# The 128x1024 tiles of normalised x are transposed by crossbar DMAs and no longer by TensorE

## The chip, the cores and the metric

The kernel runs on one core of a Trainium2 chip. The metric is the device time of one execution in microseconds (us). The kernel before was run three times: median 1556.03 us, lowest 1554.16, highest 1560.27.

A core has five engines with an instruction stream each: TensorE (PE in the profile; its weight loads are PEld), VectorE (DVE), ScalarE (ACT), GpSimd (POOL) and SyncE (SP), which here issues every DMA. They wait for each other on semaphores only.

## The reference

The input x is [2, 2048, 1024] in float32. With LN for a layer norm over the last axis without weights (eps 1e-5):

```python
xn = LN(x)
energy = einsum('bit,bjt->bij', xn, xn)                   # 2048 x 2048 for each batch
attention = softmax(max_j(energy) - energy)               # so the smallest energy weighs most
x1 = x + LN(gamma * einsum('bij,bjt->bit', attention, xn) + xn)
x2 = LN(x1)
y  = x2 @ weight.T + bias + lora(x2)                       # weight 1024 x 1024, rank-16 adapter of the batch
out = x1 + LN(y)
```

The adapter of each batch is chosen by `lora_start_indices`; the kernel adds it to the weight once for each batch.

## The kernel before

A batch of 2048 rows is 16 tiles of 128 rows (NT = 16), and the 1024 columns are 8 pieces of 128 (NK = 8). The exactness of float32 products is kept by splitting each operand into a high and a low fp16 part and adding three products (high by high, high by low, low by high): `product` at L377 to L381.

Each batch has two stages.

**The energy stage.** Energy is symmetric, so row tile j is multiplied with tiles 0 to j only: `energy_row(j)` at L405 does (j + 1) x 8 x 3 matmuls' worth of 128 columns. Both operands of these products are transposed x tiles in fp16, held in `region` under the name `xt` (tile, part, piece, column). A tile t comes to be like this:

- SP loads it into one of two buffers `x_in` (L307 to L311), DVE takes its mean and variance (`stats_x`, L601), POOL turns these into scale and bias (`norm_x`, L1102), ACT writes the normalised tile in float32 into one of two buffers `xs` (L909 to L915).
- ACT casts it to fp16, `x_high` (L917), and POOL takes the rest, `x_low` (L1106). These two are row-major and are the right operands of the attention product later.
- PE transposes the float32 tile in `xs` piece by piece into PSUM (`transpose_x`, L383, eight matmuls with the identity). ACT casts the PSUM tile to the high part of `xt` (`split_xt`, L921), DVE subtracts to get the low part (`split_xt`, L607).

The order of PE's work is written out by hand in the list `order` (L64 to L68): transpose of tile 4, energy row 3, transpose of tile 5, energy row 4, transpose of tile 6, and so on. DVE and ACT walk the same list: at each "T" ACT and DVE do the split of that tile, and DVE the statistics of the tile two further on; at each "E" DVE moves the energy blocks from PSUM to SBUF (`keep_energy`, L619). Ahead of the loop over batches tiles 0 to 3 and energy rows 0 to 2 of batch 0 are done.

**The attention and feed-forward stage.** For each of 16 row tiles: minimum, exponentials, transposes of the exponentials, the attention product (`attend`, L501), two layer norms, transpose of x2, the product with the weight (`feed_forward`, L538), the last layer norm, the residual, and the store from the one buffer `y`.

**The seam between the batches.** The end of batch 0 is interwoven with the start of batch 1: loads, statistics, norms, transposes and energy rows 0 to 2 of batch 1 stand between the last steps of batch 0 (L571 to L583 on PE, L874 to L904 on DVE, L1053 to L1076 on ACT, L1151 to L1167 on POOL, L356 to L369 on SP). The stores of row tiles 14 and 15 are on SP there, and `evacuate_y(15, 0)` (L812), which overwrites `y`, waits until the store of tile 14 has landed.

Memory is shared tightly: `region` holds `xt` in the energy stage, and in the second stage the split exponentials (tiles 1 and 2), `att` (tile 3), the weight (tiles 4 to 11), `x2t` (12), `y` (13) and `x1` (14 and 15) in the same places. So tile 3 of `xt` can be written only after the last transpose of x2 has read `att`, and tile 4 only after the last `feed_forward` of the batch before has read the weight.

## Time and profile before

| | |
|---|---|
| median of three runs | 1556.03 us |
| span of the profiled execution | 1555.3 us |
| PE busy | 97% |
| PEld, DVE, ACT, POOL busy | 49%, 46%, 29%, 22% |
| DMA | 61.15 MB, mean 39 GB/s |

The profiled execution's span is 0.7 us below the median of the runs; the page gives no other time of it, so the span is the base of the sums and 0.7 us is added at the end. The span runs from the first to the last recorded event. "Busy" of PE adds matmuls whose ends are modelled, so a busy PE says that it always had work, not that it ran at its peak. The granted clock is full (1.00, 2.4 GHz) in all of the stretches read.

### The profile page before, as it was taken

The numbers are of one execution on the slowest core, as the hardware profiler recorded it, in microseconds if no ns is written. First come the engines' busy times: TensorE is split into PE (matmuls) and PEld (weight loads), VectorE is DVE, ScalarE is ACT, GpSimd is POOL, SyncE is SP. The second block draws the span as 40 slices with busy tenths as digits, with TensorE's granted clock in tenths as the row PEclk, the third lists the DMA queues.
The fourth block names the chain that finished last, engine by engine and source line by source line (L and its number), as shares of the span: only waits on it lengthen the run. The fifth ranks groups of instructions, "written<-read, shape, count | busy, mean of one in ns | idle before, by whom it ended". The sixth has DMA issues, their size and how long they took to land.

```text
span 1555.3 us, 19562 instructions
## 1 busy us (share of the span) xinstructions
PE 1511.1 (97%) x7716; PEld 764.0 (49%) x7716; DVE 709.6 (46%) x1212; ACT 456.3 (29%) x492; POOL 340.8 (22%) x486
## 2 busy tenths in 40 slices
PE   6999989999999999999999999999999999999996
PEld 4554544444444545444555554444445545445543
DVE  5422276655544443333553223765545444433323
ACT  5312023333323323222443111232332322223321
POOL 4322001221221221222442110012222212221221
PEclk9999999999999999999999999999999999999999
DMA  4110022010000010001131000310000110000010
GB/s 127 57 39 15 0 71 70 0 55 28 28 28 27 28 55 28 28 28 54 55 111 55 28 1 1 100 41 28 28 28 27 36 47 27 28 27 28 28 55 28
DMA packets 19825, 61.15 MB, mean 39 GB/s; under 512 B 5168, under 2 KB 5168, under 8 KB 19728
## 3 DMA queue, kind: packets, MB, share of 16 engines
q1 hardware_dynamic: 19728, 59.84, 11.4%
q8 instruction: 63, 1.03, 0.3%
q14 instruction: 34, 0.28, 0.1%
HBM read 43.06 MB, written 16.78 MB: 38 GB/s over the span
## 4 chain that ended last, share of the span: by engine, by line
PE 90%; DVE 5%; issue 2%; ACT 1%; POOL 1%; DMA 1%; DVEq 0%; POOLq 0%; ACTq 0%; SPq 0%
PE ps_b L380 41%; PE ps_a L380 21%; PE ps_c L380 21%; PE ps_a L489 2%; PE ps_c L535 2%; PE ps_c L445 1%; DVE bn L593 1%; PE ps_b L390 1%; DVE region L772 1%; PE ps_c L390 1%; DMA energy<-in_L_attn_x 1%; DVE col_min L690 1%; PE ps_a L498 1%; DVE energy L753 0%; DVE region L742 0%
## 5 line engine op out<-in xcount | busy, mean ns | idle before, releaser
L380 PE MATMUL ps_b<-x_high,region 128*128 128x512 f16 x2048 | 634.7, 380 | 2.5 <-DVE region L794 2.5
L380 PE MATMUL ps_b<-x_low,region 128*128 128x512 f16 x1024 | 388.9, 380 | 0.0
L380 PE MATMUL ps_c<-region 128*128 128x512 f16 (+1 forms) x1632 | 366.3, 381 | 7.4 <-DVE region L764 5.0
L380 PE MATMUL ps_a<-region 128*128 128x512 f16 (+3 forms) x1920 | 359.8, 348 | 1.5 <-DVE region L609 1.5
L380 PEld LDWEIGHTS ps_b<-x_high,region 128*128 128x128 f16 x2048 | 201.6, 98 | 245.3 <-issue 17.3
L380 PEld LDWEIGHTS ps_a<-region 128*128 128x128 f16 x1920 | 181.4, 99 | 171.3 <-DVE region L609 1.8
L1094 POOL TENSOR_SCALAR veps<-mv 128x1 f32<-128x1 f32 x128 | 24.4, 190 | 1065.5 <-DVE mv L599 1061.6
L380 PEld LDWEIGHTS ps_c<-region 128*128 128x128 f16 (+1 forms) x1632 | 157.3, 98 | 194.4 <-issue 6.2
L593 DVE BATCH_NORM_STATS2 bn<-region 128x6 f32<-128x512 f32 x192 | 123.7, 685 | 71.1 <-POOL region L1138 68.8
L380 PEld LDWEIGHTS ps_b<-x_low,region 128*128 128x128 f16 x1024 | 100.3, 98 | 107.6 <-issue 0.3
L617 DVE TENSOR_SCALAR_CACHE_REDUCE energy<-ps_a 128x512 f32<-128x512 f32 (+2 forms) x80 | 48.8, 609 | 192.3 <-PE ps_a L380 192.3
L794 DVE SCALAR_TENSOR_TENSOR region<-ps_b,coef,region 128x1024 f32<-128x1024 f32 x32 | 41.1, 1284 | 182.1 <-PE ps_b L380 182.1
L1018 ACT ACTIVATE region<-region,ln_nb,ln_r 128x1024 f32<-128x1024 f32 x32 | 39.8, 1242 | 176.5 <-POOL ln_nb L1100 176.5
L1013 ACT ACTIVATE region<-region,ln_nb,ln_r 128x1024 f32<-128x1024 f32 x32 | 39.7, 1240 | 167.9 <-POOL ln_nb L1100 167.9
L1130 POOL TENSOR_TENSOR region<-region 128x1024 f32<-128x1024 f32 x30 | 70.7, 2356 | 40.8 <-ACT region L1018 40.8
L1138 POOL TENSOR_TENSOR region<-region 128x1024 f32<-128x1024 f32 x30 | 70.4, 2346 | 40.7 <-ACT region L1009 40.7
L953 ACT ACTIVATE energy<-energy,ebias 128x128 f32<-128x128 f32 (+15 forms) x32 | 38.4, 1201 | 125.5 <-DVE ebias L707 125.5
L1108 POOL TENSOR_TENSOR x_low<-energy,x_high 128x1024 f16<-128x1024 f32 x32 | 68.1, 2129 | 28.2 <-ACT x_high L919 28.0
L996 ACT ACTIVATE region<-region,x_nb,x_r 128x1024 f32<-128x1024 f32 x32 | 39.7, 1239 | 112.3 <-DMA region<-in_L_attn_x 111.9
L742 DVE TENSOR_TENSOR region<-ps_a,region 128x1024 f16<-128x1024 f32 (+7 forms) x46 | 42.6, 926 | 55.3 <-ACT region L977 55.3
L1009 ACT ACTIVATE region<-region,ln_nb,ln_r 128x1024 f32<-128x1024 f32 x32 | 39.7, 1240 | 94.6 <-POOL ln_nb L1100 94.6
L977 ACT ACTIVATE region<-ps_a 128x1024 f16<-128x1024 f32 (+7 forms) x46 | 36.6, 796 | 97.2 <-PE ps_a L489 94.9
(104 smaller groups left out, 1132.1 us busy)
## 6 DMA issues: line engine op xcount, KB each, us to landing
energy<-in_L_attn_x SPq DMA_DIRECT2D x32, 512.0 KB, 3.3
region<-in_L_attn_x SPq DMA_DIRECT2D x32, 512.0 KB, 4.2
out_x<-region SPq DMA_DIRECT2D x32, 512.0 KB, 2.9
region<-in_L_ffn_weight SPq DMA_DIRECT2D x16, 512.0 KB, 3.5
bias_b<-in_L_ffn_bias SPq DMA_DIRECT2D x1, 512.0 KB, 6.5
region<-in_L_ffn_lora_A SPq DMA_DIRECT2D x2, 192.0 KB, 3.1
b_raw<-in_L_ffn_lora_B SPq DMA_DIRECT2D x3, 64.0 KB, 3.8
starts_i<-L_ffn_lora_start_indices SPq DMA_DIRECT2D x1, 0.8 KB, 6.4
```

What stands on the lines that cost most here:

```text
L380: mm = nc.tensor.matmul(ps, left[u], right[v], start=first and n == 0, stop=last and n == 2)
L593: part_stats = nc.vector.bn_stats(bn[:, kind, c, :], rows[:, c * BANK:(c + 1) * BANK])
L617: nc.vector.tensor_scalar(flat[:, place * P:(place + n) * P], ps_a[:, (done % 4) * BANK:(done % 4) * BANK + n * P], 1.0, None, ALU.mult, A ...
L742: low = nc.vector.tensor_tensor(pt[:, 1, p0:p0 + n, :], source, pt[:, 0, p0:p0 + n, :], ALU.subtract)
L794: nc.vector.scalar_tensor_tensor(att, ps_b[:, :], coef[:, i % 2:i % 2 + 1], att, ALU.mult, ALU.add)\
L996: nc.scalar.activation(att, x1[:, i % 2, :], ACT.Identity, bias=x_nb[:, i:i + 1], scale=x_r[:, i:i + 1])\
L1009: nc.scalar.activation(att, att, ACT.Identity, bias=ln_nb[:, 0:1], scale=ln_r[:, 0:1]).then_inc(n_done, 1)
L1013: nc.scalar.activation(att, x1[:, i % 2, :], ACT.Identity, bias=ln_nb[:, 1:2], scale=ln_r[:, 1:2])\
L1018: nc.scalar.activation(y, y, ACT.Identity, bias=ln_nb[:, 2:3], scale=ln_r[:, 2:3]).then_inc(yn_done, 1)
L1108: nc.gpsimd.tensor_tensor(x_low[:, t, :], xs[t % 2], x_high[:, t, :], ALU.subtract).then_inc(xl_done, 1)
L1130: nc.gpsimd.tensor_tensor(y, x1[:, i % 2, :], y, ALU.add).then_inc(out_ready, 1)
L1138: nc.gpsimd.tensor_tensor(x1[:, i % 2, :], x1[:, i % 2, :], att, ALU.add).then_inc(x1_done, 1)
```

## The change

The PE transposes of x, ACT's and DVE's `split_xt` and their semaphores go away. `x_high` and `x_low` become one tensor `x_hl` (tile, part, column) of the same size. For each tile SP issues two `dma_start_transpose`, one from the high part as soon as ACT has cast it, one from the low part as soon as POOL has subtracted it; each moves 128 x 1024 fp16 (256 KB) from SBUF to SBUF and writes the eight transposed pieces into `xt`. Four semaphores `xt_dma` take their completions, 2 x 16 for each tile, and before tile t's pair the DMA queue of SP waits for the pair of tile t - 4.

`order` now runs three tiles ahead of the energy rows and not two; since PE does only its "E" entries, the list now sets the place of `stats_x` on DVE and of `norm_x` and `high_x` on ACT. The waits that protect shared memory (`y_evac` for tile 4, `out_dma` for tile 13, `x2t_t` for tile 3 of batch 1) are on SP. On the seam PE does energy rows 0, 1 and 2 of batch 1 in the places shown below, ACT casts tiles 0 and 1 earlier, POOL subtracts tile 0 earlier, and SP's loads of tiles 4 and 5 stand between the transposes. The attention product and everything behind it are unchanged.

```diff
--- before.py
+++ after.py
@@ -61,11 +61,11 @@
     HEAD = 4
-    order = [("T", HEAD)]
+    order = [("T", HEAD), ("T", HEAD + 1)]
     for j in range(HEAD - 1, NT):
         order.append(("E", j))
-        if j + 2 < NT:
-            order.append(("T", j + 2))
+        if j + 3 < NT:
+            order.append(("T", j + 3))
     x_tiles = x.rearrange("b (t p) d -> (b t) p d", p=P)
     out_tiles = out.rearrange("b (t p) d -> (b t) p d", p=P)
...
@@ -310,20 +304,43 @@
                 sp.dma_start(x_in[t % 2], x_tiles[bass.ds(b * NT + t, 1), :, :].rearrange("a p d -> (a p) d"))\
                   .then_inc(x_dma[t % 4], DMA)
+            def transpose_x(t, at):
+                sp.wait_ge(xh_done, at(xh_done, t + 1))
+                if t >= 4:
+                    sp.nop(nofuse=True)
+                    sp.wait_ge(xt_dma[t % 4], at(xt_dma[t % 4], 2 * DMA * (t // 4)))
+                sp.nop(nofuse=True)
+                sp.dma_start_transpose(xt[:, t, 0, :, :], x_hl[:, t, 0, :]).then_inc(xt_dma[t % 4], DMA)
+                sp.wait_ge(xl_done, at(xl_done, t + 1))
+                sp.nop(nofuse=True)
+                sp.dma_start_transpose(xt[:, t, 1, :, :], x_hl[:, t, 1, :]).then_inc(xt_dma[t % 4], DMA)
+
             for t in range(HEAD):
                 sp.dma_start(x_first[t], x_tiles[t]).then_inc(x_dma[t % 4], DMA)
+            load_x(HEAD, 0, counts(0), buffers=4)
+            transpose_x(0, counts(0))
+            load_x(HEAD + 1, 0, counts(0), buffers=4)
+            transpose_x(1, counts(0))
             sp.dma_start(starts_i[:, :], starts.rearrange("(a n) -> a n", a=1).to_broadcast([KR, NSTART])).then_inc(const_dma, DMA)
             sp.dma_start(gamma_b[:, :], gamma.rearrange("(a n) -> a n", a=1).to_broadcast([P, 1])).then_inc(const_dma, DMA)
             sp.dma_start(bias_b[:, :], bias.rearrange("(a n) -> a n", a=1).to_broadcast([P, D])).then_inc(const_dma, DMA)
-            for t in range(HEAD, HEAD + 2):
-                load_x(t, 0, counts(0), buffers=4)
+            transpose_x(2, counts(0))
             for a in range(NA):
                 sp.dma_start(b_raw[:, :, a * R:(a + 1) * R], lora_b[a].rearrange("(t p) r -> p t r", p=P)).then_inc(b_dma, DMA)
+            transpose_x(3, counts(0))
             with sp.Fori(0, NB) as b:
                 at = counts(b)
-                for t in range(HEAD + 2, NT):
-                    load_x(t, b, at)
+                for t in range(HEAD, NT):
+                    if t + 2 < NT:
+                        load_x(t + 2, b, at)
+                    if t == HEAD:
+                        sp.wait_ge(y_evac, at(y_evac, 0))
+                        sp.nop(nofuse=True)
+                    if t == NT - 3:
+                        sp.wait_ge(out_dma, at(out_dma, 0))
+                        sp.nop(nofuse=True)
+                    transpose_x(t, at)
                 sp.wait_ge(e_ps, at(e_ps, ECHUNKS))
                 sp.dma_start(a_mat, lora_a.rearrange("a r d -> (a r) d")).then_inc(a_dma, DMA)
@@ -362,10 +379,15 @@
                 with sp.If(b < LAST):
                     for t in range(2, HEAD):
                         load_x(t, LAST, counts(LAST))
+                    transpose_x(0, counts(LAST))
+                    load_x(HEAD, LAST, counts(LAST))
+                    transpose_x(1, counts(LAST))
+                    load_x(HEAD + 1, LAST, counts(LAST))
+                    transpose_x(2, counts(LAST))
+                    sp.wait_ge(x2t_t, at(x2t_t, NT))
+                    sp.nop(nofuse=True)
+                    transpose_x(3, counts(LAST))
                 store(NT - 2)
-                with sp.If(b < LAST):
-                    for t in range(HEAD, HEAD + 2):
-                        load_x(t, LAST, counts(LAST))
                 store(NT - 1)
             sp.wait_ge(out_dma, NB * per_batch[out_dma] + 1)
@@ -379,16 +401,6 @@
                 for n, (u, v) in enumerate(((0, 0), (0, 1), (1, 0))):
                     mm = nc.tensor.matmul(ps, left[u], right[v], start=first and n == 0, stop=last and n == 2)
                 return mm
-
-            def transpose_x(t, at):
-                pe.wait_ge(xs_done, at(xs_done, t + 1))
-                if t == HEAD:
-                    pe.wait_ge(y_evac, at(y_evac, 0))
-                elif t >= 2:
-                    pe.wait_ge(xtl_done, at(xtl_done, t - 1))
-                for k in range(NK):
-                    tr = nc.tensor.transpose(ps_xt[t][:, k * P:(k + 1) * P], xs[t % 2][:, k * P:(k + 1) * P], ident[:, :])
-                tr.then_inc(xt_t, 1)
             def energy_chunk(j, c, at, beside=None):
                 n, done = min(4, j + 1 - 4 * c), chunk_number(j, c)
@@ -404,17 +416,12 @@
             def energy_row(j, at):
-                pe.wait_ge(xtl_done, at(xtl_done, HEAD if j == 2 else j + 1))
+                pe.wait_ge(xt_dma[j % 4], at(xt_dma[j % 4], 2 * DMA * (j // 4 + 1)))
                 for c in range(chunks(j)):
                     energy_chunk(j, c, at)
-            transpose_x(0, counts(0))
-            transpose_x(1, counts(0))
-            transpose_x(2, counts(0))
-            energy_row(0, counts(0))
-            transpose_x(3, counts(0))
-            energy_row(1, counts(0))
-            energy_row(2, counts(0))
+            for j in range(HEAD - 1):
+                energy_row(j, counts(0))
             with pe.Fori(0, NB) as b:
                 at = counts(b)
...
@@ -569,17 +574,12 @@
                         feed_forward(i - 1)
                 with pe.If(b < LAST):
-                    pe.wait_ge(att_evac, at(att_evac, NT))
-                    transpose_x(0, counts(LAST))
-                    transpose_x(1, counts(LAST))
+                    energy_row(0, counts(LAST))
                 transpose_x2(NT - 1)
                 with pe.If(b < LAST):
-                    transpose_x(2, counts(LAST))
-                    energy_row(0, counts(LAST))
+                    energy_row(1, counts(LAST))
                 feed_forward(NT - 1)
                 with pe.If(b < LAST):
-                    transpose_x(3, counts(LAST))
-                    energy_row(1, counts(LAST))
                     energy_row(2, counts(LAST))
...
@@ -669,12 +659,10 @@
             with dve.Fori(0, NB) as b:
                 at = counts(b)
                 for kind, n in order[:-1]:
-                    if kind == "T":
-                        split_xt(n, at)
-                        if n + 2 < NT:
-                            stats_x(n + 2, at)
-                    else:
+                    if kind == "E":
                         keep_energy(n, at)
+                    elif n + 2 < NT:
+                        stats_x(n + 2, at)
                 dve.wait_ge(e_kept, at(e_kept, ECHUNKS - 4))
@@ -882,23 +870,18 @@
                 stats_x1(NT - 1)
                 measure_y(NT - 2)
                 with dve.If(b < LAST):
-                    split_xt(0, counts(LAST))
                     stats_x(3, counts(LAST))
                 split_x2(NT - 1)
                 with dve.If(b < LAST):
                     keep_energy(0, counts(LAST))
-                    split_xt(1, counts(LAST))
-                    split_xt(2, counts(LAST))
                     stats_x(4, counts(LAST))
+                    keep_energy(1, counts(LAST))
+                    stats_x(HEAD + 1, counts(LAST))
                 evacuate_y(NT - 1, 0)
                 stats_y(NT - 1, [0])
                 evacuate_y(NT - 1, 1)
-                with dve.If(b < LAST):
-                    split_xt(3, counts(LAST))
                 stats_y(NT - 1, [1])
                 with dve.If(b < LAST):
-                    stats_x(HEAD + 1, counts(LAST))
-                    keep_energy(1, counts(LAST))
                     keep_energy(2, counts(LAST))
                 dve.wait_ge(yn_done, at(yn_done, NT))
                 nc.vector.tensor_tensor(y, x1[:, (NT - 1) % 2, :], y, ALU.add).then_inc(out_ready, 1)
@@ -909,21 +892,13 @@
             def norm_x(t, at, rows=None):
                 act.wait_ge(x_norm, at(x_norm, t + 1))
                 if t >= 2:
-                    act.wait_ge(xt_t, at(xt_t, t - 1))
                     act.wait_ge(xl_done, at(xl_done, t - 1))
                 nc.scalar.activation(xs[t % 2], x_in[t % 2] if rows is None else rows, ACT.Identity, bias=x_nb[:, t:t + 1], scale=x_r[:, t:t + 1])\
                   .then_inc(xs_done, 1)
             def high_x(t, at):
                 act.wait_ge(xs_done, at(xs_done, t + 1))
-                nc.scalar.activation(x_high[:, t, :], xs[t % 2], ACT.Copy).then_inc(xh_done, 1)
-
-            def split_xt(t, at):
-                act.wait_ge(xt_t, at(xt_t, t + 1))
-                if t == NT - 3:
-                    act.wait_ge(out_dma, at(out_dma, 0))
-                nc.scalar.activation(xt[:, t, 0, :, :].rearrange("p k n -> p (k n)"), ps_xt[t][:, :], ACT.Copy)\
-                  .then_inc(xth_done, 1)
+                nc.scalar.activation(x_hl[:, t, 0, :], xs[t % 2], ACT.Copy).then_inc(xh_done, 1)
             act.wait_ge(const_ready, 2)
             nc.scalar.activation(esum[:, 0:1], neg_half[:, :], ACT.Exp)
...
@@ -1053,24 +1026,21 @@
                 with act.If(b < LAST):
                     norm_x(0, counts(LAST))
                     norm_x(1, counts(LAST))
-                norm_attended(NT - 1)
                 with act.If(b < LAST):
                     act.wait_ge(pv_half, at(pv_half, 2 * NT))
                     high_x(0, counts(LAST))
+                    high_x(1, counts(LAST))
+                norm_attended(NT - 1)
+                with act.If(b < LAST):
+                    norm_x(2, counts(LAST))
                 norm_x1(NT - 1)
                 with act.If(b < LAST):
-                    high_x(1, counts(LAST))
-                    split_xt(0, counts(LAST))
-                    norm_x(2, counts(LAST))
+                    high_x(2, counts(LAST))
+                    norm_x(3, counts(LAST))
                 split_x2(NT - 1)
                 norm_y(NT - 2)
                 with act.If(b < LAST):
-                    split_xt(1, counts(LAST))
-                    high_x(2, counts(LAST))
-                    norm_x(3, counts(LAST))
-                    split_xt(2, counts(LAST))
                     high_x(3, counts(LAST))
-                    split_xt(3, counts(LAST))
                     norm_x(4, counts(LAST))
                     high_x(4, counts(LAST))
                 norm_y(NT - 1)
@@ -1105,7 +1075,7 @@
             def low_x(t, at):
                 pool.wait_ge(xh_done, at(xh_done, t + 1))
-                nc.gpsimd.tensor_tensor(x_low[:, t, :], xs[t % 2], x_high[:, t, :], ALU.subtract).then_inc(xl_done, 1)
+                nc.gpsimd.tensor_tensor(x_hl[:, t, 1, :], xs[t % 2], x_hl[:, t, 0, :], ALU.subtract).then_inc(xl_done, 1)
             for t in range(3):
                 norm_x(t, counts(0))
@@ -1153,10 +1123,10 @@
                     norm_x(1, counts(LAST))
                 residual(NT - 1)
                 with pool.If(b < LAST):
+                    low_x(0, counts(LAST))
                     norm_x(2, counts(LAST))
                 norm_residual(NT - 1)
                 with pool.If(b < LAST):
-                    low_x(0, counts(LAST))
                     low_x(1, counts(LAST))
                     norm_x(3, counts(LAST))
                 finish_y(NT - 2)
```

Left out: semaphores and their counts, `xt_dma` for `xtl_done` in two waits of PE, `split_xt` of DVE.

**SP at the start of the program.** Names are out<-in; `energy` holds the buffers `x_in` and `xs`, `region` holds `xt`. Before:

```order
L314 DMA energy<-in_L_attn_x 128x1024 x4
L315 DMA starts_i<-in_L_ffn_lora_start_indices 48x4
L316 DMA gamma_b<-in_L_attn_gamma 128x1
L317 DMA bias_b<-in_L_ffn_bias 128x1024
L310 DMA energy<-in_L_attn_x 128x1024 x2
L321 DMA b_raw<-in_L_ffn_lora_B 128x8x16 x3
```

Now, behind the four first loads:

```order
L304 DMA energy<-in_L_attn_x 128x1024
L313 DMA_TRANSPOSE region<-x_hl 128x8x128
L316 DMA_TRANSPOSE region<-x_hl 128x8x128
L304 DMA energy<-in_L_attn_x 128x1024
L313 DMA_TRANSPOSE region<-x_hl 128x8x128
L316 DMA_TRANSPOSE region<-x_hl 128x8x128
L324 DMA starts_i<-in_L_ffn_lora_start_indices 48x4
L325 DMA gamma_b<-in_L_attn_gamma 128x1
L326 DMA bias_b<-in_L_ffn_bias 128x1024
L313 DMA_TRANSPOSE region<-x_hl 128x8x128
L316 DMA_TRANSPOSE region<-x_hl 128x8x128
L329 DMA b_raw<-in_L_ffn_lora_B 128x8x16 x3
```

The pair of tile 3 follows behind these. The constants and the adapter's loads now stand between the pairs of tiles 1, 2 and 3.

**SP on the seam.** From the loads of tiles 2 and 3 of batch 1 to the stores of row tiles 14 and 15. Before:

```order
L310 DMA energy<-in_L_attn_x 128x1024 [waits xs_done] x2
L362 UNCONDITIONAL_BRANCH
L344 DMA out_x<-region 128x1024 [waits out_ready]
L366 COMPARE_AND_BRANCH
L310 DMA energy<-in_L_attn_x 128x1024 [waits xs_done] x2
L366 UNCONDITIONAL_BRANCH
L343 REGISTER_ALU
L344 DMA out_x<-region 128x1024 [waits out_ready]
```

Now, behind the loads of tiles 2 and 3 (L313 the high part, L316 the low part, L304 the loads of tiles 4 and 5):

```order
L313 DMA_TRANSPOSE region<-x_hl 128x8x128
L316 DMA_TRANSPOSE region<-x_hl 128x8x128
L304 DMA energy<-in_L_attn_x 128x1024
L313 DMA_TRANSPOSE region<-x_hl 128x8x128
L316 DMA_TRANSPOSE region<-x_hl 128x8x128
L304 DMA energy<-in_L_attn_x 128x1024
L313 DMA_TRANSPOSE region<-x_hl 128x8x128
L316 DMA_TRANSPOSE region<-x_hl 128x8x128
L313 DMA_TRANSPOSE region<-x_hl 128x8x128
L316 DMA_TRANSPOSE region<-x_hl 128x8x128
L379 UNCONDITIONAL_BRANCH
L361 DMA out_x<-region 128x1024 x2
```

The store of row tile 14 now stands behind four pairs of transposes, and the pair of tile 4 behind the store of row tile 15.

**PE on the seam.** From behind `feed_forward(14)`. `ps_a` takes the energy, `ps_c` the last feed-forward. Before:

```order
L390 MATMUL ps_b<-ident,energy 128x128 x8
L390 MATMUL ps_a<-ident,energy 128x128 x8
L571 UNCONDITIONAL_BRANCH
L535 MATMUL ps_c<-ident,region 128x128 x8
L576 COMPARE_AND_BRANCH
L390 MATMUL ps_b<-ident,energy 128x128 x8
L380 MATMUL ps_a<-region 128x128 x24
L576 UNCONDITIONAL_BRANCH
L380 MATMUL ps_c<-region 128x512 x48
L580 COMPARE_AND_BRANCH
L390 MATMUL ps_a<-ident,energy 128x128 x8
L380 MATMUL ps_a<-region 128x256 x24
```

Now:

```order
L402 MATMUL ps_a<-region 128x128 x24
L576 UNCONDITIONAL_BRANCH
L542 MATMUL ps_c<-ident,region 128x128 x8
L579 COMPARE_AND_BRANCH
L402 MATMUL ps_a<-region 128x256 x24
L579 UNCONDITIONAL_BRANCH
L402 MATMUL ps_c<-region 128x512 x48
L582 COMPARE_AND_BRANCH
L402 MATMUL ps_a<-region 128x384 x24
```

Energy row 0 (128x128) now comes ahead of the transpose of x2 (`ps_c<-ident,region`), and row 1 (128x256) ahead of the last feed-forward; the four groups of eight x transposes are gone.

## Rows read from the trace of the kernel before

**Rows 1.** The page: busy time of each engine, share, instructions.
```profile
PE 1511.1 (97%) x7716; PEld 764.0 (49%) x7716; DVE 709.6 (46%) x1212; ACT 456.3 (29%) x492; POOL 340.8 (22%) x486
```

**Rows 2.** Stretches: us, busy us (instructions) by engine, PEclk, DMA share, GB/s.
```profile
4.00:5.00 1.00, 0.00 (x0) 0.00 (x0) 0.37 (x1) 0.00 (x0) 0.00 (x0) 1.00 1.21 393
...
30.40:199.00 168.60, 168.60 (x935) 89.42 (x933) 57.47 (x133) 36.42 (x34) 33.18 (x42) 1.00 0.09 29
...
764.90:793.50 28.60, 24.17 (x169) 15.78 (x168) 17.51 (x30) 15.64 (x15) 15.02 (x19) 1.00 0.18 58
793.50:962.00 168.50, 168.50 (x935) 89.50 (x934) 53.63 (x113) 36.42 (x34) 35.77 (x44) 1.00 0.11 35
```

**Rows 3.** The chain of waits, energy stage of batch 0: start, us, what.
```profile
19.38 2.56 PE ps_a L380 x24
...
30.57 5.18 PE ps_a L380 x24
35.75 0.87 PE ps_b L390 x8
36.62 6.52 PE ps_a L380 x48
43.14 0.88 PE ps_c L390 x8
44.02 7.80 PE ps_a L380 x48
51.82 0.87 PE ps_b L390 x8
```

**Rows 4.** DMA issues: kind, count, KB each, median us from issue to landing.
```profile
energy<-in_L_attn_x SPq DMA_DIRECT2D x32, 512.0 KB, 3.3
...
out_x<-region SPq DMA_DIRECT2D x32, 512.0 KB, 2.9
...
b_raw<-in_L_ffn_lora_B SPq DMA_DIRECT2D x3, 64.0 KB, 3.8
```

**Rows 5.** The timeline at the start: start, us, engine, line, operation.
```profile
2.67 0.74 SPq L315 DMA_DIRECT2D starts_i<-L_ffn_lora_start_indices  x1
3.45 0.42 SPq L316 DMA_DIRECT2D gamma_b<-in_L_attn_gamma  x1
3.91 0.45 SPq L317 DMA_DIRECT2D bias_b<-in_L_ffn_bias  x1
...
8.98 1.06 ACT L919 ACTIVATE x_high<-energy 128x1024 f16<-128x1024 f32 x1
...
12.47 2.90 SPq L321 DMA_DIRECT2D b_raw<-in_L_ffn_lora_B  x3
...
13.88 2.12 POOL L1108 TENSOR_TENSOR x_low<-energy,x_high 128x1024 f16<-128x1024 f32 x1
```

**Rows 6.** The timeline on the seam.
```profile
771.77 10.53 PE L380 MATMUL ps_c<-region 128*128 128x512 f16 x48
...
777.06 2.13 POOL L1108 TENSOR_TENSOR x_low<-energy,x_high 128x1024 f16<-128x1024 f32 x1
777.13 0.35 SPq L344 DMA_DIRECT2D out_x<-region  x1
...
779.58 2.12 POOL L1108 TENSOR_TENSOR x_low<-energy,x_high 128x1024 f16<-128x1024 f32 x1 [0.39 <-ACT x_high L919]
...
784.12 0.69 DVE L819 TENSOR_TENSOR region<-ps_c,bias_b 128x512 f32<-128x512 f32 x1
...
786.04 1.21 DVE L609 TENSOR_TENSOR region<-ps_a,region 128x1024 f16<-128x1024 f32 x1
...
789.62 1.24 ACT L1018 ACTIVATE region<-region,ln_nb,ln_r 128x1024 f32<-128x1024 f32 x1 [1.70 <-POOL ln_nb L1100]
...
791.91 1.22 DVE L904 TENSOR_TENSOR region<-region 128x1024 f32<-128x1024 f32 x1
...
793.15 0.35 SPq L344 DMA_DIRECT2D out_x<-region  x1
```

**Rows 7.** The chain of waits on the seam and behind it.
```profile
799.80 6.52 PE ps_a L380 x48
806.32 0.88 PE ps_c L390 x8
807.20 7.80 PE ps_a L380 x48
```

29 lines of the change are left out of this document (6 added, 23 removed).

## The prediction

> **What bounds the kernel now.** Read first the page's busy times: PE has work for 97% of the span, no other engine for half of it [rows 1]. Then cut the span at the stages and ask where PE is idle [rows 2]. In the two energy stages it is busy for the whole of the stretch (168.60 of 168.60 us, 168.50 of 168.50) at the full clock, while DVE and ACT are busy for a third and a fifth of it; the idle time there is all theirs. On the seam between the batches PE is idle for 28.60 - 24.17 = 4.4 us. So work taken from PE in an energy stage is won, as long as what replaces it is never late; work taken from ACT and DVE there is worth nothing.
>
> The chain of waits tells what a transposed tile costs PE. A group of eight transposes stands in it with 0.87 or 0.88 us between two energy rows [rows 3]. The energy rows themselves are 5.18, 6.52 and 7.80 us for rows 3, 4 and 5: each row is 1.3 us longer than the one before, so row j takes about 1.3 (j + 1) us.
>
> **What is removed.** 32 groups x 0.87 = 28 us of PE; that is the cap of the gain, 1.8%. I count by place. Behind the start of energy row 4 ten groups (tiles 6 to 15) are left in each batch, all in stretches where PE is never idle: 10 x 0.87 = 8.7 us for each batch. The other twelve groups (tiles 0 to 5) lie where PE also waits for tiles, so there I take the time at which row 4 starts, before and after: 36.62 us in batch 0 [rows 3], 799.80 in batch 1 [rows 7]. The splits of ACT and DVE (the latter 1.21 us [rows 6]) go too; they are off the path in the energy stage.
>
> **What a crossbar DMA costs.** No row shows one. Two times matter: T, for which a transpose holds the one queue of SP and its 16 engines, and the landing, T plus a tail. The nearest rows are those of b_raw: 1024 runs of 64 bytes each, as the transpose has 1024 source runs (128 rows x 8 pieces) of 256 bytes. Three of them were issued in 2.90 us [rows 5], 0.97 each, and landed 3.8 us after their issue [rows 4], so the tail is 2.8 us. To the 0.97 I add the other 192 KB at the 393 GB/s that the loads reached [rows 2], 0.5 us: I take T = 1.5, landing 4.3. Lower end: the data alone, 256 KB at 393 GB/s, 0.7 us, or even half hidden behind its neighbour, 0.5. Upper end: if the crossbar works in runs of 64 bytes like those of b_raw, a transpose is 4096 of them, 4 x 0.97 = 3.9 us.
>
> The Trainium skill states (Advanced Engine Details and Errata, X-Bar Transpose (TRN2)) that transpose DMAs are as fast as ordinary ones, about 350 to 400 GB/s. By it T would be near 0.7 and the time some 9 us under my forecast; no run here shows it yet.
>
> **Start of batch 0.** ACT has the high part of tile 0 at 10.0, POOL the low part at 13.88 + 2.12 = 16.0 [rows 5]. Its last transpose is issued at 16.1 and lands at 20.4, where row 0 began at 19.38 before [rows 3]. Then the queue of SP decides, not the engines: from 16.1 it has the low part of tile 0, the load of tile 5 (0.4, like the store's 0.35 [rows 6]), the pair of tile 1, three constants (0.74 + 0.42 + 0.45 = 1.6 [rows 5]), the pair of tile 2, b_raw (2.9), the pair of tile 3. That is 16.1 + 7 T + 4.9 = 31.5, landed at 34.3. Row 3 starts then and takes 5.2; the pair of tile 4 is out by 34.9 and landed by 37.7, ahead of the end of row 3 at 39.5. So row 4 starts at 39.5, 2.9 us later than before; with the 8.7 behind it batch 0 gains 5.8 us.
>
> **Steady part.** A tile costs the queue 2 T + 0.4 (its load) = 3.4 us, and PE spends 6.5 us on row 4 and more on each later one. The cover is thus at least 3 us a tile. The statistics of tile t come on DVE behind row t - 5 and the chain behind them (statistics, norm, cast, subtraction of 2.1 us, landing) is about 12 us, against the four rows t - 4 to t - 1, at least 26 us from t = 8 on. ACT and POOL each have under 4 us of work for a tile. Nothing is late there.
>
> **The seam.** Two things move. First, the store of row tile 14 was issued at 777.13 [rows 6] and now stands behind the pair of tile 3. POOL has the low part of tile 2 at 779.2 and of tile 3 at 781.7 [rows 6]: from 779.2 the queue has low 2, high 3, low 3, so the last is out at 783.7; the store lands 2.9 later, 0.4 of issue before it, at 786.6 to 787.0. I take 786.6. DVE's first evacuation of the last y, which was at 784.12, waits for it. Second, tile 4's pair is behind the store of row tile 15. From that evacuation to this store the rows of before have 793.15 - 784.12 = 9.0 us, in which DVE had `split_xt` (1.21) and then waited for energy row 2 [rows 6]; without both, `norm_y` comes 1.1 us earlier, ends at 789.8, and the last addition of 1.2 us follows it: 6.9 us. So the store is at 793.5, the load of tile 6 behind it, the pair of tile 4 from 794.3 to 797.3, landed at 800.1. PE has the last feed-forward of 10.4 us about 2 us later than its 771.77 of before [rows 6], since row 1 now stands ahead of it, then rows 2 and 3 (3.9 + 5.2), so row 3 ends near 793 and PE idles some 7 us. Row 4 starts 0.3 us later than before. That the x transposes are gone from the seam is thus worth nothing: their time becomes a wait for tile 4. With the 8.7 behind it batch 1 gains 8.4 us.
>
> **Sum.** 5.8 + 8.4 = 14.2 us off a span of 1555.3 gives 1541.1, and with the 0.7 around it 1541.8; I say 1541. It moves by about 10 us for each us of T between 0.5 and 3, since seven transposes at the start and five to six on the seam are in a row before row 4. With T = 0.5 the head gives 11.0 and batch 1 11.9: 1533. With T = 3.9 the same walk gives row 6 of batch 0 at 75.7 (before 52.7), less 7.0 for the eight groups left, and row 6 of batch 1 at 828.5 (before 815.9), less 7.0: 22 us more, 1578.
>
> **Rivals.**
>
> *A. The transpose holds the queue for longer (slower than before).* Place: SP's queue from tile 0 to tile 5 in each batch. From about T = 2.1 the gain is under 0.5%, from T = 2.8 it is gone, and from 3.0 on 2 T + 0.4 also passes the 6.5 us of row 4, so that rows 4 and 5 become paced by the queue. At T = 3.9: 1578. For it: a transpose has to move elements in pieces far smaller than a load's, and the small-run DMAs are the only ones here that hold SP for 1 us. Against it: DMA engines are busy for a tenth of the energy stage [rows 2], so there is room for anything short of that.
>
> *B. The blocks go one by one.* If each 128x128 piece costs what a small-run DMA of 64 KB did, T = 8 x 0.97 = 7.8 us. A tile then costs 16 us of queue; the last tile of batch 0 lands near 272 and row 15 began at about 199 - 16 x 1.3 = 178 before [rows 2], and that of batch 1 some 83 us late: 94 + 83 us, 1733. Against it stands only that one instruction issues all eight pieces.
>
> The Trainium skill's table of transposes (VectorE: DVE Perf Modes, The three transpose paths) has 1309 ns for one 128x128 tile over the crossbar, where TensorE takes 390 ns. Eight of them in a row would be 10.5 us; this page speaks against the change, the other one for it, and only the trace of after can tell. For TensorE the trace here has 0.11 us a piece in a run of eight.
>
> *C. The transposes are quick, but the seam gives more back.* If the seam's store and pair are not serial with anything (T near 0.5) and PE takes up the free time, batch 0 gains 11 and batch 1 12 us: 1533.
>
> *D. Within the noise.* T between 2.1 and 3.2 gives 1548 to 1564.
>
> **How the numbers follow.** My forecast (T 1.0 to 2.1, 1536 to 1548) has 35%, C 23%, D 14%, A beyond 1564 24%, B 4%. A measurement of this kernel can tell about 0.5%, 7.8 us, from no change. So faster than 1548.2: 58%; within: 14%; slower than 1563.8: 28%. The forecast's own range is 1536 to 1548. The range for 8 in 10 reaches from 1532 (the lower end of T, with 1 us for my arithmetic) up to 1575, just short of the upper end of T.
>
> **What would show it.** In the profile of after: (1) no L390 groups and no idle time of PE between rows 6 and 15 of either batch, each energy stage from row 4 on 8.7 us shorter; (2) the issue and landing time of the transposes, which decides it all: 1.5 and 4.3 us here; (3) PE's wait for tile 3 near 34 us; (4) on the seam a wait of PE of 5 to 8 us ahead of row 4 with tile 4's transposes as releaser, and `evacuate_y(15, 0)` released by the store; (5) attention and feed-forward unchanged. Waits of PE for transposes in front of rows 5 to 8 would mean A, in front of all rows B. It would be wrong in kind if PE's matmuls themselves got slower while the crossbar writes, or if loads beside transposes took much longer than 3.3 us [rows 4].

## The result, and the profile after

| | before | changed |
|---|---|---|
| median | 1556.03 us (7 runs) | 1550.6 us (7 runs) |
| lowest, highest | 1554.16, 1560.27 | 1548.98, 1551.43 |
| ratio to before | 1 | 0.996, interval 0.995 to 0.997 |
| span of the profiled execution | 1555.3 us | 1547.2 us |

One run of the kernel before, at 1608.35 us, is left out of the range as disturbed. The change is worth 5.4 us, 0.35%; the forecast was 15. By the bound of 0.5% that is no change, though its sign is sure. A second timing of the same two kernels, below, gave 0.9954 (0.994 to 0.997).

The page of the changed kernel, with the busy times (against [rows 1]) and the DMA queue of SP (packets, MB, share of 16 engines; the kernel before had 19728, 59.84, 11.4%):

```profile
PE 1487.5 (96%) x7460; PEld 734.1 (47%) x7460; DVE 672.6 (43%) x1180; ACT 427.0 (28%) x460; POOL 340.6 (22%) x486
...
q1 hardware_dynamic: 87312, 76.63, 18.3%
```

PE has 256 matmuls less and 24 us less busy time, so the work is gone; the span is only 8 us shorter. DVE and ACT have lost their splits. The 64 transposes brought 87312 - 19728 = 67584 packets, 1056 each, for 16.8 MB: rows of 256 bytes, not of 64. The queue's packets took 18.3% x 1547.2 - 11.4% x 1555.3 = 105.8 us more of all 16 engines. By the packet records 100 us of this are the transposes' own, 1.6 us each; the rest are the loads, which got a little slower beside them (those of x landed 4.2 us after their issue in the median, before 3.3 [rows 4]).

The crossbar DMAs of the changed kernel, high parts (L313) and low parts (L316): issue time in ns as minimum, median, maximum, and for each the landing in us:

```profile
L313 SPq DMA_TRANSPOSE region<-x_hl x32: 1231/1237/2740, 9.7 to 881.9; - x32
...
DMA to landing us min/median/max: 3.1/4.5/6.0
```
```profile
L316 SPq DMA_TRANSPOSE region<-x_hl x32: 1232/1236/2484, 15.7 to 883.2; - x32
...
DMA to landing us min/median/max: 3.0/3.1/5.1
```

One alone holds SP for 1.23 us and lands 3.1 us after its issue; in a row some hold it for up to 2.5 us, and once 2.7. The seven in a row at the start of batch 0, from the low part of tile 0 at 15.68 to that of tile 3, took 10.7 us of SP, 1.53 each: the forecast's T of 1.5. Its landing of 4.3 stands between 3.1 and the 4.5 of the high parts. What the forecast feared, a slow crossbar, did not happen.

So where did the gain go? Who PE waited for, in the changed kernel: sum in us, times, longest.

```profile
PE ps_a L402 <- DMA region<-x_hl: 31.4, 6, 18.8
PE ps_a L402 <- issue: 1.0, 1, 1.0
```

18.8 us are the first tile. The other five waits, 12.6 us, are 1.5, 2.9 and 2.0 us at the start of batch 0 and 2.9 and 3.3 on the seam. The timeline of PE shows them (start, us, what, in brackets the idle time ahead and its releaser). First the start:

```profile
18.84 2.72 PE L402 MATMUL ps_a<-region 128*128 128x128 f16 x24 [18.84 <-DMA region<-x_hl]
23.05 2.79 PE L402 MATMUL ps_a<-region 128*128 128x256 f16 x24 [1.50 <-DMA region<-x_hl]
28.77 17.45 PE L402 MATMUL ps_a<-region 128*128 128x384 f16 x96 [2.92 <-DMA region<-x_hl]
48.26 12.03 PE L402 MATMUL ps_a<-region 128*128 128x512 f16 x59 [2.04 <-DMA region<-x_hl]
```

then the seam:

```profile
765.10 1.50 PE L402 MATMUL ps_a<-region 128*128 128x128 f16 x24
766.82 1.09 PE L542 MATMUL ps_c<-ident,region 128*128 128x128 f32 x8 [0.22 <-ACT region L986]
770.81 5.30 PE L402 MATMUL ps_a<-region 128*128 128x256 f16 x24 [2.89 <-DMA region<-x_hl]
775.90 10.77 PE L402 MATMUL ps_c<-region 128*128 128x512 f16 x48
786.50 4.06 PE L402 MATMUL ps_a<-region 128*128 128x384 f16 x24
791.56 5.35 PE L402 MATMUL ps_a<-region 128*128 128x512 f16 x24 [1.00 <-issue]
800.17 6.17 PE L402 MATMUL ps_a<-region 128*128 128x512 f16 x20 [3.26 <-DMA region<-x_hl]
```

Energy row 1 on the seam (128x256, 24 matmuls) takes 5.30 us behind a wait of 2.89; the same row takes 2.79 at 23.05. Stretches of the changed kernel show why; the column behind POOL's is the granted clock:

```profile
28.00:36.00 8.00, 7.24 (x32) 3.72 (x33) 1.30 (x7) 0.34 (x1) 0.00 (x0) 0.79 1.04 197
48.00:56.00 8.00, 7.74 (x32) 3.58 (x33) 3.37 (x9) 2.78 (x3) 3.61 (x5) 0.79 1.00 224
```

Behind each of the longer waits PE runs for some microseconds at 1.2 GHz in place of 2.4. The recorded clock of this execution has 6.8 us at half in the first energy stage and 10.2 us in the second. The kernel before had none in either [rows 2]: there PE did the x transposes themselves in these places, and from the first rise of the clock on its waits stayed at 1.5 us, as ahead of energy row 2 on the seam of before:

```profile
787.31 4.07 PE L380 MATMUL ps_a<-region 128*128 128x384 f16 x24 [1.51 <-DVE region L609]
```

A wait of this length is not followed by half clock every time: in e1, below, the same place on the seam has the longer wait and row 1 at full speed, and in e2 nothing slow follows 2.06 us ahead of row 5.

```profile
766.15 2.79 PE L402 MATMUL ps_a<-region 128*128 128x256 f16 x24 [3.18 <-DMA region<-x_hl]
```

### The profile page after: what moved, and what is told of

It reads as the page before. It is cut to its first block, busy times and chain, and to the rows that moved or that the text cites. A ratio compares the mean times of both kernels' runs of the same rounds, so it can differ in the third digit from the quotient of the medians.

```text
span 1547.2 us, 19118 instructions
## 1 busy us (share of the span) xinstructions
PE 1487.5 (96%) x7460; PEld 734.1 (47%) x7460; DVE 672.6 (43%) x1180; ACT 427.0 (28%) x460; POOL 340.6 (22%) x486
## 2 busy tenths in 40 slices
DMA packets 87408, 77.92 MB, mean 50 GB/s; under 512 B 72752, under 2 KB 72752, under 8 KB 87312
## 3 DMA queue, kind: packets, MB, share of 16 engines
q1 hardware_dynamic: 87312, 76.63, 18.3%
## 4 chain that ended last, share of the span: by engine, by line
PE 88%; DVE 5%; issue 2%; POOL 1%; DMA 1%; ACT 1%; SPq 1%; DVEq 0%; POOLq 0%
PE ps_b L402 41%; PE ps_c L402 22%; PE ps_a L402 20%; PE ps_a L496 2%; PE ps_c L542 2%; PE ps_c L452 1%; DVE bn L593 1%; DMA region<-x_hl 1%; DVE region L760 1%; POOL x_hl L1078 1%; PE ps_a L505 1%; DVE energy L741 0%; DVE col_min L678 0%; DVE region L730 0%; PE ps_a L484 0%
## 5 line engine op out<-in xcount | busy, mean ns | idle before, releaser
L402 PE MATMUL ps_b<-x_hl,region 128*128 128x512 f16 x3072 | 688.6, 380 | 2.5 <-DVE region L782 2.5
L402 PEld LDWEIGHTS ps_b<-x_hl,region 128*128 128x128 f16 x3072 | 298.6, 98 | 352.9 <-issue 16.9
L402 PE MATMUL ps_a<-region 128*128 128x512 f16 (+3 forms) x1920 | 364.1, 354 | 32.4 <-DMA region<-x_hl 31.4
L991 ACT ACTIVATE region<-region,ln_nb,ln_r 128x1024 f32<-128x1024 f32 x32 | 39.7, 1241 | 177.8 <-POOL ln_nb L1070 177.8
L986 ACT ACTIVATE region<-region,ln_nb,ln_r 128x1024 f32<-128x1024 f32 x32 | 39.7, 1240 | 165.2 <-POOL ln_nb L1070 165.2
L896 ACT ACTIVATE energy<-energy,x_nb,x_r 128x1024 f32<-128x1024 f32 x32 | 39.7, 1240 | 164.9 <-POOL x_nb L1070 160.8
L969 ACT ACTIVATE region<-region,x_nb,x_r 128x1024 f32<-128x1024 f32 x32 | 39.7, 1239 | 105.7 <-DMA region<-in_L_attn_x 105.2
L1078 POOL TENSOR_TENSOR x_hl<-energy,x_hl 128x1024 f16<-128x1024 f32 x32 | 68.1, 2129 | 0.9 <-ACT x_hl L901 0.7
L982 ACT ACTIVATE region<-region,ln_nb,ln_r 128x1024 f32<-128x1024 f32 x32 | 39.7, 1240 | 93.3 <-POOL ln_nb L1070 93.3
L593 DVE BATCH_NORM_STATS2 bn<-energy 128x6 f32<-128x512 f32 x64 | 41.1, 685 | 52.4 <-DMA energy<-in_L_attn_x 36.5
## 6 DMA issues: line engine op xcount, KB each, us to landing
region<-in_L_ffn_lora_A SPq DMA_DIRECT2D x2, 192.0 KB, 2.9
```

Of the source, the lines that this page charges most:

```text
L402: mm = nc.tensor.matmul(ps, left[u], right[v], start=first and n == 0, stop=last and n == 2)
L593: part_stats = nc.vector.bn_stats(bn[:, kind, c, :], rows[:, c * BANK:(c + 1) * BANK])
L896: nc.scalar.activation(xs[t % 2], x_in[t % 2] if rows is None else rows, ACT.Identity, bias=x_nb[:, t:t + 1], scale=x_r[:, t:t + 1])\
L969: nc.scalar.activation(att, x1[:, i % 2, :], ACT.Identity, bias=x_nb[:, i:i + 1], scale=x_r[:, i:i + 1])\
L982: nc.scalar.activation(att, att, ACT.Identity, bias=ln_nb[:, 0:1], scale=ln_r[:, 0:1]).then_inc(n_done, 1)
L986: nc.scalar.activation(att, x1[:, i % 2, :], ACT.Identity, bias=ln_nb[:, 1:2], scale=ln_r[:, 1:2])\
```

## Stage by stage

For every profile I cut the span at five starts on PE and DVE, among them the first transpose of the minimum, which ends the energy stage, and the first addition of the attended rows. Before, then changed:

```profile
198.29 0.27 PE L462 MATMUL ps_b<-ident,energy 128*128 128x128 f32 x1
...
261.63 1.28 DVE L794 SCALAR_TENSOR_TENSOR region<-ps_b,coef,region 128x1024 f32<-128x1024 f32 x1
```
```profile
196.51 0.27 PE L469 MATMUL ps_b<-ident,energy 128*128 128x128 f32 x1
...
261.78 1.28 DVE L782 SCALAR_TENSOR_TENSOR region<-ps_b,coef,region 128x1024 f32<-128x1024 f32 x1
```

Lengths in us, in brackets the us at half clock within them (the record of the clock begins at its first rise to full, at 22 to 29 us):

| profile | energy 0 | attention start 0 | to the seam | energy 1 | attention start 1 | rest |
|---|---|---|---|---|---|---|
| before | 198.3 (0) | 63.3 (3.4) | 503.3 | 196.5 (0) | 65.0 (6.8) | 528.9 |
| before, again | 198.4 (0) | 65.8 (10.2) | 503.3 | 196.1 (0) | 63.4 (3.4) | 528.9 |
| changed | 196.5 (6.8) | 65.3 (6.8) | 503.3 | 189.9 (10.2) | 62.2 (0) | 530.0 |
| changed, again | 193.5 (0) | 67.8 (13.7) | 503.3 | 190.8 (10.2) | 65.1 (6.8) | 528.8 |
| e1, POOL's order | 191.7 (0) | 65.1 (6.8) | 503.3 | 191.9 (10.2) | 67.8 (13.7) | 528.9 |
| e2, constants early | 191.7 (0) | 66.1 (10.2) | 503.3 | 191.0 (10.2) | 65.1 (6.8) | 528.7 |
| e3, filler, first form | 196.7 (0) | 67.8 (13.7) | 503.3 | 192.3 (3.4) | 63.7 (3.4) | 528.8 |
| e4, seam | 193.3 (0) | 65.3 (6.8) | 503.3 | 189.2 (6.8) | 65.3 (6.8) | 528.9 |
| e5, e1 + e2 + e4 | 190.2 (0) | 63.7 (3.4) | 503.3 | 188.7 (3.4) | 67.8 (13.7) | 528.9 |
| e6, e5 and tile 4 early | 190.1 (0) | 63.7 (3.4) | 503.3 | 187.0 (3.4) | 66.1 (10.2) | 528.9 |
| e7, transposes put back | 201.3 (0) | 66.1 (10.2) | 503.3 | 199.2 (10.2) | 63.7 (3.4) | 528.7 |
| e8, one DMA a tile | 200.6 (10.2) | 65.3 (6.8) | 504.4 | 192.0 (10.2) | 62.2 (0) | 530.1 |
| e9, filler in waits | 193.2 (0) | 67.7 (13.7) | 503.3 | 190.9 (3.4) | 65.2 (6.8) | 528.8 |
| e10, e6 and filler | 188.0 (0) | 63.7 (3.4) | 503.3 | 188.0 (3.4) | 63.8 (3.4) | 530.1 |

The start of the attention stage, where no kernel here differs from another, is between 62.2 and 67.8 us long, and its length goes by its time at half clock alone: over the 28 such stretches of the 14 profiles a straight line gives 62.3 us and 0.4 us more for each us at half clock. The amount changes from one execution to the next of the same kernel (3.4 and 10.2 before, 6.8 and 13.7 changed). So 4 or 5 us of one profile say nothing on a kernel, and one must compare stage by stage, or medians.

The mean granted clock is on record for the unprofiled executions too. Over 73 of the kernel before it was 0.9941, so behind the first rise 2 x 0.0059 x 1555 = 18 us were at half clock; over the 13 of the changed kernel it was 0.9888, or 35 us. Among the executions of one and the same kernel, 153 in all, one was 0.38 us longer for each us more at half clock, much as in the stages above.

In the energy stages the changed kernel gained 1.8 and 6.4 us in its first profile, 4.8 and 5.5 in the second (against the means 198.35 and 196.3 of before), 9.3 us on average. The medians gained 5.4 to 5.8.

## The experiments

Ratios are to the kernel before, on the same chip. The changed kernel itself has 0.996 and, again, 0.9954. What a run gains on it is taken below from 0.996; against the second timing each gain is 0.9 us smaller, and the intervals of e1, e2, e4 and e9 touch or overlap those of the changed kernel (0.995 to 0.997 and 0.994 to 0.9969). Those of e5, e6 and e10 lie clear below, those of e3, e7 and e8 clear above.

**e1: POOL's order.** In the changed kernel POOL does the low part of tile t behind the norm of tile t + 1, and that waits for the statistics of t + 1 on DVE:

```profile
41.59 0.19 POOL L1064 TENSOR_SCALAR veps<-mv 128x1 f32<-128x1 f32 x1 [13.61 <-DVE mv L599]
...
42.80 2.13 POOL L1078 TENSOR_TENSOR x_hl<-energy,x_hl 128x1024 f16<-128x1024 f32 x1
```

POOL sat idle for 13.6 us with the high part of tile 5 ready from 28.3 on. What it waited for are the statistics of tile 6 on DVE:

```profile
39.82 1.29 DVE L593 BATCH_NORM_STATS2 bn<-energy 128x6 f32<-128x512 f32 x2 [0.33 <-DVE bias_b L656]
```

On SP the two halves of tile 5 are 8.9 us apart:

```profile
36.16 1.83 SPq L313 DMA_TRANSPOSE region<-x_hl  x1
45.01 1.23 SPq L316 DMA_TRANSPOSE region<-x_hl  x1
```

```diff
                 norm_x(HEAD + 1, at)
-                for t in range(HEAD, NT):
+                low_x(HEAD, at)
+                for t in range(HEAD + 1, NT):
                     low_x(t, at)
-                    if t + 2 < NT:
-                        norm_x(t + 2, at)
+                    if t + 1 < NT:
+                        norm_x(t + 1, at)
```

> POOL subtracts tile t before it works on the norm of tile t+1; nothing else differs from the changed kernel. Theory 1 (the gain is lost because low parts come late from POOL, which stands behind the statistics of the next tile): the low part of tile 5 is out near 38 us instead of 45.0, PE's wait of 2.0 us ahead of energy row 5 and the half-clock stretch behind it (about 1.7 us more) go, so 3 to 4 us less, 1547. Theory 2 (SP's queue and the crossbar set the pace at the start): no change, 1550.6 within 1 us. Theory 3 (only the granted clock matters and it falls where it likes): no change beyond 2 us, and half clock at other places.

Measured: 1546.49 us, ratio 0.9938 (0.9924 to 0.9952), about 3.5 us under the changed kernel. The pair of tile 5 in e1:

```profile
36.44 1.23 SPq L313 DMA_TRANSPOSE region<-x_hl  x1
37.76 1.99 SPq L316 DMA_TRANSPOSE region<-x_hl  x1
```

Its low part is out at 37.8, and no wait is left ahead of row 5. Theory 1 holds for this tile; theory 2, for which nothing could be gained here, falls.

**e2: the constants early.**

```diff
+            (starts_i, gamma_b, bias_b and the three b_raw)
             load_x(HEAD, 0, counts(0), buffers=4)
             transpose_x(0, counts(0))
             load_x(HEAD + 1, 0, counts(0), buffers=4)
             transpose_x(1, counts(0))
-            (starts_i, gamma_b, bias_b)
             transpose_x(2, counts(0))
-            (b_raw x3)
             transpose_x(3, counts(0))
```

> The three constants and the three adapter loads are issued by SP right behind the four first loads, in the gap in which SP waits, instead of between the transposes of tiles 1, 2 and 3. Theory 1: rows 2 and 3 start 3 to 5 us earlier at the start of batch 0, the 2.9 us wait ahead of row 2 falls under 1 us and its half-clock stretch goes (1.9 us); but DVE's constants and the statistics of tile 6 move with it, so the wait ahead of row 5 stays; 4 us less, 1546.5. Theory 2 (crossbar pace): rows 2 and 3 gain only the 3.3 us of issue, about 2 us less. Theory 3: no change beyond 2 us.

Measured: 1545.46, ratio 0.9931 (0.9918 to 0.9944), about 4.5 us less. From row 1 on PE goes through five chunks (120 matmuls) without a wait, and the one ahead of row 5 stays, as theory 1 had it. Row 3 starts 3 us earlier than in the changed kernel, row 2 only 1.5, since here the clock rose at 26.4 us and row 1 was slow:

```profile
23.04 20.01 PE L402 MATMUL ps_a<-region 128*128 128x256 f16 x120 [1.56 <-DMA region<-x_hl]
45.10 5.13 PE L402 MATMUL ps_a<-region 128*128 128x512 f16 x23 [2.06 <-DMA region<-x_hl]
```

**e3: filler on PE, first form.**

```diff
+            def warm(n):
+                for _ in range(n):
+                    nc.tensor.transpose(ps_b[:, 0:P], ident[:, :], ident[:, :])
...
+                warm({1: 8, 2: 24}.get(j, 0))
                 energy_row(j, counts(0))
...
+                        warm({4: 24, 5: 16}.get(n, 0))
                         energy_row(n, at)
...
+                    pe.wait_ge(att_evac, at(att_evac, NT))
+                    warm(24)
                     energy_row(1, counts(LAST))
```

> PE does useless transposes of the identity into an unused PSUM place where it would wait: 8 ahead of row 1, 24 ahead of row 2, 16 ahead of row 5, 24 ahead of row 1 on the seam and 24 ahead of row 4 (0.11 us each, 12 us in all with both batches). The order of the work that counts is that of the changed kernel. Theory of the clock (a wait of 2 to 3 us at PE is followed by 3.4 us and more at half clock, which costs as much again as the wait): no half-clock rows at the start and on the seam, 4 to 7 us less in spite of the added work, 1545. Theory 1 alone (late tiles, clock no matter): no change or up to 2 us more, since the filler fills waits and overshoots a little.

Measured: 1553.61, ratio 0.9984 (0.9975 to 0.9992), 3 to 4 us more than the changed kernel. A badly built test: the 24 ahead of row 4 ran in batch 0 too and the 16 ahead of row 5 in batch 1 too, where PE had no wait, and that is 4.4 us of plain work. The trace shows the first as 2.78 us between rows 3 and 4 with no idle time about it. Its time therefore can't decide on the clock, though its profile has no half clock in the first energy stage and 3.4 us in the second; e9 repeats it.

**e4: the seam.** On POOL `low_x(1)` stands right behind `low_x(0)`; on SP:

```diff
                     transpose_x(0, counts(LAST))
-                    load_x(HEAD, LAST, counts(LAST))
                     transpose_x(1, counts(LAST))
+                    load_x(HEAD, LAST, counts(LAST))
                     load_x(HEAD + 1, LAST, counts(LAST))
+                store(NT - 2)
+                with sp.If(b < LAST):
                     transpose_x(2, counts(LAST))
...
                     transpose_x(3, counts(LAST))
-                store(NT - 2)
```

> On the seam POOL subtracts tile 1 right behind tile 0, SP issues both pairs ahead of the load of tile 4, and the store of row tile 14 stands ahead of the pairs of tiles 2 and 3. Theory 1: PE's wait of 2.9 us ahead of row 1 and the half clock behind it (2.5 us) go, the first evacuation of the last y comes 4 to 6 us earlier, and row 4 of batch 1 starts 4 to 6 us earlier on the seam's own count: 1545. Rival (the seam is bound by the last feed-forward and the chain behind it, evacuation, norm, store, pair of tile 4): only 0 to 2 us less, the wait ahead of row 4 grows by what row 1 gains.

Measured: 1548.43, ratio 0.995 (0.9937 to 0.9964), 1 to 2 us less, within the noise of the changed kernel's ratio. The wait ahead of row 1 is gone, but 1.9 us appear ahead of the transpose of x2 and 1.9 ahead of the last feed-forward, and row 4 still waits:

```profile
761.91 1.50 PE L403 MATMUL ps_a<-region 128*128 128x128 f16 x24
765.27 1.09 PE L543 MATMUL ps_c<-ident,region 128*128 128x128 f32 x8 [1.86 <-ACT region L987]
766.20 2.78 PE L403 MATMUL ps_a<-region 128*128 128x256 f16 x24
770.92 10.53 PE L403 MATMUL ps_c<-region 128*128 128x512 f16 x48 [1.94 <-DVE region L798]
...
795.47 10.71 PE L403 MATMUL ps_a<-region 128*128 128x512 f16 x55 [4.23 <-DMA region<-x_hl]
```

From the start of the seam to row 4 there are 33.6 us where the changed kernel has 35.1. The rival had it right.

**e5: e1, e2 and e4 together.**

> The edits of e1 (POOL's order), e2 (constants early) and e4 (seam) together. Theory 1 (late tiles, each wait of PE at the start and on the seam costs its length and, if it is over 2 us, half-clock time behind it): the first energy stage, 198.3 us before, 196.5 changed, 191.7 in e1 and e2, falls to about 188; the second, 189.9 and 189.1 in e4, to about 188; sum 10 us less than the changed kernel: 1541. Theory 2 (the gains of e1 and e2 are the same us, since both only take the half clock away at the start): no better than e2, 1545.

Measured: 1540.89, ratio 0.9905 (0.989 to 0.992), some 8.5 us under the changed kernel, close to the 9.5 of the three alone. Theory 2 falls. In its profile the second stage is 188.7 as expected, the first 190.2 and not 188.

**e6: the pair of tile 4 ahead of the store of row tile 15.**

```diff
+                with sp.If(b < LAST):
+                    load_x(HEAD + 2, LAST, counts(LAST))
+                    sp.wait_ge(y_evac, counts(LAST)(y_evac, 0))
+                    sp.nop(nofuse=True)
+                    transpose_x(HEAD, counts(LAST))
                 store(NT - 1)
```

The same two stand ahead of the loop for batch 0, and the loop begins with tile 5.

> e5 and in addition the load of tile 6 and the pair of tile 4 of the next batch are issued ahead of the store of row tile 15, so that they wait for the last evacuation and no longer for norm, addition and store behind it. Theory (row 4 of batch 1 waits for the chain evacuation, norm, addition, store, pair of tile 4, as the changed kernel's trace shows with 3.3 us and e1's with 6.5 us of wait): the wait ahead of row 4 falls under 1 us, the second energy stage to 184 to 185 us, 4 us less than e5: 1537. Rival (rows 5 and 6 then wait for tile 6, whose statistics stand behind the same addition on DVE): 0 to 1 us less than e5.

Measured: 1538.55, ratio 0.9892 (0.9871 to 0.9912). The second energy stage is 187.0, 1.7 us under e5, and the wait ahead of row 4 is 3.14 us, down from 4.03. So neither number was met, and the intervals of e5 and e6 overlap. The low part of tile 4 now waits on POOL. Ahead of it there stand the last norm of y, done at 780.0, 2.7 us in which POOL waits for nothing that the trace shows, and the norm of tile 5; it is issued at 786.2:

```profile
783.96 2.13 POOL L1083 TENSOR_TENSOR x_hl<-energy,x_hl 128x1024 f16<-128x1024 f32 x1
...
786.16 1.23 SPq L316 DMA_TRANSPOSE region<-x_hl  x1
```

**e7: the removed work put back.**

```diff
                     if kind == "E":
+                        warm(8 if n > 5 else 0)
                         energy_row(n, at)
```

> The changed kernel, and PE does 8 useless transposes of the identity ahead of each of the energy rows 6 to 14 of both batches, 18 groups, where the kernel before had those of x. This measures the term of the sum alone. If a group costs PE 0.87 us as the chain of waits before showed: 15.7 us more than the changed kernel, 1566. If PE had slack there (rows bound by something else now): under 8 us more.

Measured: 1564.33, ratio 1.0058 (1.0043 to 1.0072). Against 0.996 that is 0.98%, 15.2 us, for 18 groups: 0.85 us each (0.90 against the second timing), as the chain of before said [rows 3]. So in the steady part every group removed is won in full. This term of the sum holds.

**e8: one DMA for each tile.**

```diff
-                sp.dma_start_transpose(xt[:, t, 0, :, :], x_hl[:, t, 0, :])
...
-                sp.dma_start_transpose(xt[:, t, 1, :, :], x_hl[:, t, 1, :])
+                sp.dma_start_transpose(xt[:, t, :, :, :].rearrange("p s k n -> p (s k) n"),
+                                       x_hl[:, t, :, :].rearrange("p s n -> p (s n)"))
```

Left out: the semaphores and their counts.

> The changed kernel with one crossbar DMA of 128x2048 fp16 for each tile, issued when the low part is there, in place of two of 128x1024. If the issue time goes by the bytes: it holds SP for 2.3 to 2.5 us and lands about 4.3 to 5 us after issue, tiles come about 1.2 us later than now where the low part is what is waited for, and the waits at the start and on the seam grow: 2 to 4 us more. If a fixed part rules: about 1.4 us of issue and 3.2 us to landing, and the time is the same or 1 us less, since the queue is free for longer.

Measured: 1556.15, ratio 1.0004 (0.9994 to 1.0015), by the ratios 6.8 us more than the changed kernel, more than either expectation had. The DMA of twice the size holds SP for a median of 1.93 us, between the two expectations, and lands after 4.4:

```profile
L315 SPq DMA_TRANSPOSE region<-x_hl x32: 1317/1928/3697, 15.7 to 890.2; - x32
...
DMA to landing us min/median/max: 4.2/4.4/7.1
```

Row 0 starts 1.3 us later (20.14) and the waits of PE for tiles grow from 31.4 to 39.1 us. Tiles that come this much later take away the whole gain of the change: that is how thin the cover is at the start and on the seam.

**e9: filler only inside waits.** `filler(n)` is the `warm(n)` of e3.

```diff
             for j in range(HEAD - 1):
+                filler((0, 8, 24)[j])
                 energy_row(j, counts(0))
+            filler(16)
...
                 transpose_x2(NT - 1)
                 with pe.If(b < LAST):
+                    pe.wait_ge(att_evac, at(att_evac, NT))
+                    filler(24)
                     energy_row(1, counts(LAST))
...
                     energy_row(2, counts(LAST))
+                    filler(24)
```

> The changed kernel with useless transposes of the identity on PE only where its trace shows PE waiting, and never longer than the wait: 8 ahead of row 1, 24 ahead of row 2 and 16 behind it at the start (waits of 1.5, 2.9 and, ahead of row 5, 2.0 us), on the seam 24 ahead of row 1 and 24 behind row 2 (waits of 2.9 and 3.3). Nothing that counts is moved, so tiles come no earlier. Theory of the clock: no half clock in either energy stage (17 us of it in the changed kernel's trace, each worth about 0.45 us): the stages fall from 196.5 and 189.9 to about 192.5 and 186, 7 us less, 1543. If the clock does not matter: both stages as they are, within 1 us.

Measured: 1546.06, ratio 0.9934 (0.9912 to 0.9956): 3 to 4 us less than the changed kernel, with tiles that come no earlier and useless work added. The interval still overlaps those of the changed kernel. But the clock moved with the time: its six executions have a mean of 0.9925, 23 us at half clock against the changed kernel's 35, and 12 us less of it at 0.38 would be 4.4 us. At the start rows 1 and 2 come at the same times as in the changed kernel (23.07 and 28.73), but row 2 is followed by its filler at 32.64, after 3.9 us. In the changed kernel DVE could take the row over at 34.56 only, 5.8 us after its start:

```profile
34.56 0.56 DVE L612 TENSOR_SCALAR_CACHE_REDUCE energy<-ps_a 128x384 f32<-128x384 f32 x1 [8.24 <-PE ps_a L402]
```

Rows 1 and 2 in e9, and the stretch with the clock, now full:

```profile
23.07 2.79 PE L402 MATMUL ps_a<-region 128*128 128x256 f16 x24
25.70 2.78 PE L419 MATMUL ps_b<-ident 128*128 128x128 f32 x24
28.73 4.07 PE L402 MATMUL ps_a<-region 128*128 128x384 f16 x24 [0.25 <-DMA region<-x_hl]
32.64 1.91 PE L419 MATMUL ps_b<-ident 128*128 128x128 f32 x16
```
```profile
28.00:36.00 8.00, 7.75 (x53) 5.17 (x52) 2.71 (x16) 0.15 (x1) 0.00 (x0) 1.00 1.11 166
```

Five profiles with crossbar transposes have the first rise of the clock early. Two have bare waits, the changed kernel (22.0 us) and e8 (22.8), and they fell back to half clock in the first energy stage, for 6.8 and 10.2 us. Three have filler, e3, e9 and e10 (22.1 to 22.8), and they did not; in e10 the tiles also came earlier. The second profile of the changed kernel (e12) did not fall back either, with its rise at 26.4. Its first stage, 193.5, is as short as e9's 193.2, so the length of this one stage proves nothing for the filler. On the seam row 4 still waited 3.0 us, 3.4 us at half clock stayed there, and the stage was no shorter than in the changed kernel's profiles (190.9 against 189.9 and 190.8), as the rival had it. So the clock theory has the rows at the start and the mean clock of all executions for it, not the stage on the seam, and its 7 us were too many.

**e10: e6 with filler.** 8 ahead of row 1 at the start, 24 behind row 2 on the seam.

> e6 with 8 such fillers ahead of row 1 at the start and 24 behind row 2 on the seam, where e6 still waits 1.5 and 3.1 us. Theory of the clock: the 3.4 us of half clock behind the wait ahead of row 4 go, second energy stage 187.0 to 185.5, 1.5 us less than e6: 1537, which five rounds can hardly tell from e6. If the filler gets in the way: 1 to 2 us more.

Measured: 1537.37, ratio 0.9876 (0.9858 to 0.9893), the fastest kernel of the study, 19 us or 1.2% under before. Its interval overlaps that of e6, so the filler's own part is not shown. In its profile 3.4 us at half clock stayed on the seam, and the second stage was 188.0 and not 185.5.

**e11 and e12: before and changed, again.**

> The kernel before, unchanged, for a second profile. What is asked is whether the half clock at the start of the attention stages (3.4 us in the first, 6.8 in the second in its first profile) belongs to the kernel or falls anew in every execution. If anew: the same stages with another amount, anything from 0 to 14 us, and about 0.4 us more of length for each us of it; energy stages as before, 198.3 and 196.5, without half clock. If it belongs to the kernel: 3.4 and 6.8 again. Time as before.

> The changed kernel, unchanged, for a second profile and a second timing on the chip of e11. If the half clock in the energy stages follows from the waits: again 7 to 14 us of it behind the waits ahead of rows 2 and 5 and on the seam, stages of 195 to 198 and 189 to 192 us; in the attention stages another amount than 6.8 and 0. Time 0.4% under the kernel before, 1550.

Measured: 1.0003 (0.9994 to 1.0012) and 0.9954 (0.994 to 0.9969). The stages stand in the table. The half clock at the start of attention fell anew in each execution, in both kernels; in the energy stages of before there was again none. In those of the changed kernel it was 10.2 us again on the seam, but none in batch 0, and that stage was 193.5, under the 195 to 198 expected. In this execution the first rise to full came later, at 26.4 us; row 1 was slow for it, and the waits behind it were shorter:

```profile
23.58 4.14 PE L402 MATMUL ps_a<-region 128*128 128x256 f16 x24 [2.03 <-DMA region<-x_hl]
29.14 4.07 PE L402 MATMUL ps_a<-region 128*128 128x384 f16 x24 [1.43 <-DMA region<-x_hl]
33.88 11.87 PE L402 MATMUL ps_a<-region 128*128 128x512 f16 x72 [0.66 <-DMA region<-x_hl]
46.97 13.31 PE L402 MATMUL ps_a<-region 128*128 128x512 f16 x73 [1.22 <-DMA region<-x_hl]
```

## Why the prediction was wrong

**Right.** That an energy stage of PE has no slack, and 0.87 us a group (e7: 0.85). The size of T (1.23 of SP alone, 1.53 in the row at the start, taken as 1.5), and that the transfers would be neither the bound nor a matter of blocks one by one: rivals A and B fall with it. The time itself, 1550.6, is one that rival D had (1548 to 1564), but D's reason, a T above 2.1, is not what happened. The row-4 start in batch 0 (39.5 forecast; row 2's end at 34.5 and row 3's 5.2 us give 39.7), and in batch 1 (0.3 us later than before forecast, 800.17 against 799.80 [rows 7] measured). That the first evacuation of the last y is released by the store of tile 14 (786.6 forecast, 785.6 measured), and that the seam is worth nothing.

Part of this agreement is luck. At the start the last transpose of tile 3 was out at 31.2, as forecast, but landed 3.1 us after its issue and so at 33.1, not 34.3:

```profile
29.98 1.26 SPq L316 DMA_TRANSPOSE region<-x_hl  x1
```

It did not set row 3's start. PE came out of row 2 at 34.5 only, held up by the wait of 2.9 us and the half clock, and the forecast wait for tile 3 did not occur. On the seam the wait of 2.9 us ahead of row 1 and the half clock on it were in no sum; with them row 3 ended at 796.9 and not near 793, and PE's wait ahead of row 4 was 3.3 us instead of 7.

Of the two pages of the Trainium skill that the forecast weighed, the one on the crossbar (Advanced Engine Details and Errata, X-Bar Transpose (TRN2)) has 350 to 400 GB/s; the trace has 256 KB in 1.6 us of the engines, some 160 GB/s, so the measurement decides against it. The table of transposes (VectorE: DVE Perf Modes, The three transpose paths), with 1309 ns for one 128x128, can't be added up over the blocks of one DMA either: eight of them held SP for 1.23 us.

**Wrong: "Nothing is late there".** In the steady part the forecast gave tile t four energy rows of cover and 12 us of chain and began the account at t = 8. It read the list `order` on DVE, but not the order on POOL, where the low part of t stands behind the norm of t + 1. In the kernel before, the value of the low part was needed only by the attention product, and that place cost nothing. The change put it on the path: tile 5's low part waited for the statistics of tile 6, which on DVE stand behind energy row 2 and 4.7 us of constants. Price: the 2.0 us wait ahead of row 5 and the half clock behind it. e1 gives 2.5 to 3.5 us back.

**Wrong: the clock was in no term.** The forecast priced each wait of PE at its length. The rows before show the clock at full with waits of 1.5 us; the change made waits of 2 to 3.3 us, and in the first profile each of the four from 2.0 us up is followed by half clock, 17 us in the two energy stages.

**The sum of what was missed.** Row 4 starts where it was forecast, in both batches, so what the energy stages missed lies behind it, where 8.7 us each were to be won. From row 4 to the end of the stage the kernel before takes 161.7 us in both, the changed one 156.8 and 154.8, so 3.8 and 1.8 us are missing. PE works without a pause there but for the wait ahead of row 5, so each us at half clock costs half a us. In batch 0 the missing are the wait of 2.0 ahead of row 5 and half of the 3.4 us at half clock behind it, 1.7; in batch 1 half of the 3.4 us behind row 4's wait, 1.7. In the second profile 1.3 us are missing in batch 0, where the wait ahead of row 5 was 1.2 and no half clock followed, and 2.3 in batch 1, where 4.4 us at half clock follow row 4's start, 2.2. So the late low part of tile 5 and the half clock are the whole of it, within 0.2 us.

**Open.** In the profiles the energy stages gained 9.3 us on average, in the medians the kernel gained 5.4 to 5.8. The rest must lie in the attention stages, whose half clock is drawn anew each time. The starts of attention add up to 128.3 and 129.2 us in the two profiles of before, and to 127.5 and 132.9 in those of the changed kernel. The mean clocks of all executions have 16 us more at half clock in the changed kernel, at 0.38 some 6.2 us. Of the 37 and 38 us in its two profiles, 17.0 and 10.2 lie in the energy stages. Together with 1.2 to 2 us for the wait ahead of row 5 this makes 7.4 to 8.2 of the 8.4 to 8.8 us between the 14.2 forecast and the medians. Why the amount differs between executions, and why not every wait of 2 to 3 us is followed by half clock, no run shows.

## What to carry to other kernels

When a result gets a second reader that is on the critical path, read the in-order queue of the engine that makes it again: what stood last there at no cost now sets the pace. In a kernel bound by TensorE, work taken off it must leave no holes: a hole of 2 to 3 us can cost nearly as much again in half clock (1.7 us behind the 2.0 ahead of row 5), so move the late tile first (e1, e2 and e4 together: 8.5 us for a few moved lines). Filling what is left kept the clock up at the start (e9); on the seam no gain was shown. Compare such kernels stage by stage, since a single profile swings by 5 us in stages that nobody touched.

## What the runs showed of the hardware

- A crossbar transpose of 128x1024 fp16 within SBUF, alone: 1.23 us on the issuing queue, 3.0 to 3.1 us to landing, 1056 packets (1024 of 256 bytes and 32 of 4), 1.6 us of the 16 engines; several in a row hold the queue for 1.2 to 2.5 us each. 128x2048: 1.9 us and 4.2 to 4.4.
- Time at half clock costs this kernel 0.4 us for each us both at the start of attention and over whole executions, and half a us where PE never waits, in the energy stage; the same program gets 3.4 to 13.7 us of it at the same place from one execution to the next.
- TensorE's clock was low until 22 to 29 us from the start, and energy rows 0 and 1 ran at half speed until then. In the kernel before and in the runs with filler at the start it rose at 22.1 to 22.8 us in all five profiles, in the changed kernel at 22.0 in one execution and at 26.4 in another.
